# A two-layer decoder on one core: where row statistics, masks and scan inputs are computed

**Profiler page.** The page is one execution under the profiler, slowest core; times in us unless marked ns, Lnnn a source line. Parts: engine busy times, 40 slices in busy tenths (PEclk is TensorE's granted clock), DMA queues, the critical chain, the costliest instruction groups (busy, mean ns, idle before and its releaser), DMA issues. The chain is left out here.

```text
span 741.2 us, 14187 instructions
## 1 busy us (share of the span) xinstructions
PE 649.5 (88%) x4387; PEld 468.0 (63%) x4402; DVE 464.9 (63%) x1246; ACT 444.8 (60%) x1465; POOL 212.7 (29%) x374
## 2 busy tenths in 40 slices
PE   2799999879999999999455599999489989999988
PEld 1567776665466666766343388887356656677688
DVE  4778989970456566655898688888668851112233
ACT  1589998954465665666434399999257754432410
POOL 2334545310012222223211667776012210000000
PEclk9989999978999999999869699999679999999999
DMA  7200000000454765534000000000020000100102
GB/s 206 79 1 2 2 2 2 1 1 1 91 126 99 176 159 125 126 92 105 0 1 0 0 3 2 2 3 1 19 69 1 1 1 16 57 28 28 42 0 57
DMA packets 56240, 32.06 MB, mean 43 GB/s; under 512 B 2290, under 2 KB 54507, under 8 KB 56171
## 3 DMA queue, kind: packets, MB, share of 16 engines
q1 hardware_dynamic: 55451, 30.69, 16.5%
q10 hardware_dynamic: 720, 0.52, 0.2%
HBM read 20.07 MB, written 11.14 MB: 42 GB/s over the span
## 5 line engine op out<-in xcount | busy, mean ns | idle before, releaser
L817 ACT ACTIVATE self_prob<-self_pS,self_mx 128x128 f32<-128x128 f32 x256 | 73.8, 387 | 15.3 <-DVE self_mx L724 13.3
L1126 POOL TENSOR_TENSOR wide_prob<-wide_prob,wide_rec 128x385 f32<-128x385 f32 (+1 forms) x48 | 42.0, 875 | 136.1 <-DVE wide_rec L1078 136.1
L1583 DVE TENSOR_TENSOR eo<-ex_pE,b 64x512 f32 (+1 forms) x32 | 22.0, 689 | 90.3 <-PE ex_pE L1550 90.1
L1565 ACT ACTIVATE ex_hT<-ex_pH,ex_b 128x512 f32<-128x512 f32 x64 | 41.5, 687 | 54.8 <-DVE ex_b L1576 41.4
L1136 ACT ACTIVATE wide_prob<-wide_pS,wide_mx 128x77 f32<-128x77 f32 x256 | 61.1, 349 | 19.3 <-DVE wide_mx L1071 19.0
L577 ACT ACTIVATE cross_prob<-cross_pS,cross_mx 128x77 f32<-128x77 f32 x256 | 63.5, 360 | 10.7 <-DVE cross_mx L489 10.6
L1550 PEld LDWEIGHTS ex_pE<-w,ex_hT 128*128 128x128 f32 x512 | 58.3, 192 | 3.3 <-issue 3.3
L1550 PE MATMUL ex_pE<-w,ex_hT 128*128 128x128 f32 x512 | 58.3, 275 | 0.0
L1539 PE MATMUL ex_pH<-slotsT,w 128*128 (+1 forms) x128 | 56.2, 593 | 1.6 <-PEq L1358 1.6
L724 DVE TENSOR_REDUCE self_mx<-self_pS 128x4 f32<-128x512 f32 x64 | 43.6, 683 | 15.5 <-remote 8.4
L424 PE MATMUL cross_pS<-cross_kmask,cross_qk 128*128 128x308 f32 x128 | 48.3, 461 | 5.8 <-ACT cross_prob L577 5.8
(11 more groups left out here) (250 smaller groups left out, 1599.3 us busy)
## 6 DMA issues: line engine op xcount, KB each, us to landing
wide_mixed<-wide_mixed_hbm SPq DMA_DIRECT2D x16, 576.0 KB, 4.4
wide_mixed_hbm<-wide_made SPq DMA_DIRECT2D x10, 512.0 KB
w<-in_L_ffn_w_dram SPq DMA_DIRECT2D x16, 256.0 KB, 2.8
wide_mixed_hbm<-wide_made SPq DMA_DIRECT2D x6, 384.0 KB
x<-in_x_dram SPq DMA_DIRECT2D x4, 256.0 KB, 4.3
out_dram<-cb_res SPq DMA_DIRECT2D x4, 256.0 KB, 2.3
wide_mixed_hbm<-wide_made SPq DMA_DIRECT2D x6, 128.0 KB
wide_mixed_hbm<-wide_made SPq DMA_DIRECT2D x7, 104.0 KB
```

What stands on the lines that cost most here:

```text
L817: ins = act.activation(prob[:, g, i, :], SC(v)[:, i, :], ACT.Exp, bias=mx[:, g, i:i + 1])
L1126: pool.tensor_tensor(heads(t, g), heads(t, g), rec[:, t % 2, own(g)].unsqueeze(2).broadcast_to([128, HEADS[g], C2]), ALU.mult).then_inc(s. ...
```

**Timings so far.**

| what | value |
|---|---|
| median of 3 runs | 743.22 us (743.09 to 743.47) |
| the profiled execution's own time | 742.94 us |
| its span | 741.2 us |
| mean granted TensorE clock | 0.942 |
| TensorE, VectorE, ScalarE, GpSimd busy | 649.5, 464.9, 444.8, 212.7 us |
| stretch 390 to 430 us: TensorE, VectorE, ScalarE, GpSimd busy | 24.11, 31.64, 17.48, 14.20 us; clock 0.79 |
| stretch 20 to 210 us: the same | 172.18, 133.97, 139.80, 64.51 us; clock 0.94 |

**Task.**

```python
x = x + self_attention(layernorm(x))          # 16 heads of 8, rope, causal
x = x + wide_cross_attention(layernorm(x), ctx)   # 16 heads of 64, mask
x = x + linear_fp8(layernorm(x)) + bias
# scan: g = x@Wg + bg; v = x@Wv + bv; d = x@Wd + bd
x = x + linear_scan(sigmoid(g) * tanh(v), 0.001 + 0.998 * sigmoid(d))
x = x + narrow_cross_attention(layernorm(x), ctx) # 16 heads of 8
x = x + soft_moe(rmsnorm(layernorm(x)))       # 8 experts, 64 slots each
```

**Modification.** Five parts. (1) The opening block loads rows 0 to 3 of x; the other twelve are loaded by the next block, ahead of its other loads. (2) In self attention the statistics of rows 4 to 15 are taken in iteration 1 and not 0, and their chain is spread over iterations 2 and 3. (3) In the linear stage the bias is added to x by GpSimd, independent of the product; the chain of rows 12 to 15 stands one iteration earlier. (4) In the scan ScalarE normalises the rows, GpSimd makes the scan's input, the three products are signalled one by one, and TensorE's order is changed. (5) In cross attention the chains are dealt out over iterations, the last chain covers 8 rows and not 12, and GpSimd's masks of the first three iterations wait for the normalised rows.

```diff
 # opening block
-            for g in range(4):
-                sp.dma_start(m.x[:, 4 * g:4 * g + 4, :], d.x[4 * g:4 * g + 4].rearrange("b t f -> t b f")).then_inc(m.s_x[g], 16)
+            sp.dma_start(m.x[:, 0:4, :], d.x[0:4].rearrange("b t f -> t b f")).then_inc(m.s_x[0], 16)
...
     def loads(sp):
+        for g in range(1, 4):
+            sp.dma_start(m.x[:, 4 * g:4 * g + 4, :], d.x[4 * g:4 * g + 4].rearrange("b t f -> t b f")).then_inc(m.s_x[g], 16)
 # cross attention, VectorE
-                if t == B + 1:
-                    stats_done(dve, m, "cross", AHEAD)
...
-                if t == 1:
-                    for step in range(2):
-                        scale_step(dve, m, B // 2, B, step)
...
-                if t == 1:
-                    for step in range(2, SCALE_STEPS):
-                        scale_step(dve, m, B // 2, B, step)
-                if t == B + 1:
-                    row_scale(dve, m, 0, AHEAD, rms=True)
+                if 2 <= t < 2 + SCALE_STEPS:
+                    scale_step(dve, m, B // 2, B, t - 2)
+                if B // 2 + 5 <= t < B // 2 + 5 + RMS_STEPS // 2:
+                    if t == B // 2 + 5:
+                        stats_done(dve, m, "cross", B // 2)
+                    for step in range(2):
+                        scale_step(dve, m, 0, B // 2, 2 * (t - B // 2 - 5) + step, rms=True)
 # cross attention, GpSimd
+                if t < 3:
+                    wait(pool, s.xn, t + 2)
                 if valid(t):
                     for g in range(NG):
 # self attention, VectorE
-                if t == 2:
-                    for step in range(2):
-                        scale_step(dve, m, 4, B, step)
...
-                if t == 0:
-                    first_stats(dve, m, 4, B)
-                if t == 2:
-                    for step in range(2, SCALE_STEPS):
-                        scale_step(dve, m, 4, B, step)
                 rest(t - 2, 2)
                 top(t - 1, 2)
                 rest(t - 2, 3)
+                if t == 1:
+                    first_stats(dve, m, 4, B)
+                if 2 <= t < 4:
+                    for step in range(2):
+                        scale_step(dve, m, 4, B, 2 * (t - 2) + step)
 # scan, TensorE: transposes, then products, then the transpose of h; each product signals
-                    for i, w in enumerate((m.wg, m.wvs, m.wd)):
-                        ins = pe.matmul(pG[k % 2][:, i, :, :], w[:, :], xnT[:, k % 2, :, :], start=True, stop=True)
-                    ins.then_inc(s.pr, 1)
+                    for i, w in ((2, m.wd), (0, m.wg), (1, m.wvs)):
+                        pe.matmul(pG[k % 2][:, i, :, :], w[:, :], xnT[:, k % 2, :, :], start=True, stop=True).then_inc(s.pr, 1)
 # scan, ScalarE
+            def scan_rows(t):
+                wait(act, s.nb, 1 if t < NS // 2 else 2)
+                wait(act, s.xt, t - 1)
+                for i in range(G):
+                    b = G * t + i
+                    ins = act.activation(xn[:, t % 2, i, :], m.x[:, b, :], ACT.Identity, bias=nb[:, b:b + 1], scale=m.rstd[:, b:b + 1])
+                ins.then_inc(s.xn, 1)
...
+            scan_rows(0)
             for t in range(NS + 1):
+                if t + 1 < NS:
+                    scan_rows(t + 1)
 # linear and scan, GpSimd
-                wait(pool, l.yc, t + 1)
-                wait(pool, l.res, t - 1)
-                pool.tensor_tensor(yb[:, q, :, :], y16[:, q, :, :], m.ffn_bias[:, :].unsqueeze(1).broadcast_to([128, LG, 128]),
-                                   ALU.add).then_inc(l.yb, 1)
+                rows = slice(LG * t, LG * t + LG)
+                wait(pool, l.x8, t + 1)
+                pool.tensor_tensor(m.x[:, rows, :], m.x[:, rows, :], m.ffn_bias[:, :].unsqueeze(1).broadcast_to([128, LG, 128]),
+                                   ALU.add).then_inc(l.xbias, 1)
...
+                wait(pool, s.thg, k + 1)
+                pool.tensor_scalar(th[:, q, 0, :, :], th[:, q, 0, :, :], 1.0, None, ALU.add).then_inc(s.gate, 1)
+                wait(pool, s.gate, k + 1)
+                wait(pool, s.th, k + 1)
+                pool.tensor_tensor(inp[:, q, :, :], th[:, q, 0, :, :], th[:, q, 1, :, :], ALU.mult).then_inc(s.inp, 1)
 # linear and scan, VectorE
-                    scan_rows(0)
-                    scan_rows(1)
+                    shift(0, B // 2)
...
-                if t == 2:
+                if t == 1:
                     row_scale(dve, m, AHEAD, B)
...
-                    wait(dve, l.yb, k + 1)
-                    dve.tensor_tensor(m.x[:, rows, :], m.x[:, rows, :], yb[:, k % 2, :, :], ALU.add).then_inc(l.res, 1)
+                    wait(dve, l.yc, k + 1)
+                    wait(dve, l.xbias, k + 1)
+                    dve.tensor_tensor(m.x[:, rows, :], m.x[:, rows, :], y16[:, k % 2, :, :], ALU.add).then_inc(l.res, 1)
...
+            stats_done(dve, m, "lin", B)
+            row_scale(dve, m, B // 2, B)
+            shift(B // 2, B)
...
-                if t < NS:
-                    scan_rows(t)
-                if t == 2:
-                    stats_done(dve, m, "lin", B)
-                    row_scale(dve, m, B // 2, B)
...
-                    wait(dve, s.th, k + 1)
-                    wait(dve, s.h, k - 1)
-                    dve.scalar_tensor_tensor(out=inp[:, q, :, :], in0=th[:, q, 0, :, :], scalar=1.0, in1=th[:, q, 1, :, :],
-                                             op0=ALU.add, op1=ALU.mult).then_inc(s.inp, 1)
 # route (the stage after cross attention), VectorE
-                            scale_step(dve, m, AHEAD, B, step, rms=True)
+                            scale_step(dve, m, B // 2, B, step, rms=True)
```

More of the change, by code:

```diff
@@ L499, in _ @@
             normalise(dve, m, xn[:, 0, :], 0).then_inc(s.xn, 1)
-            for t in range(N + 1):
+            for t in range(N):
                 v = NG * (t - 1)
-                if t == B + 1:
-                    stats_done(dve, m, "cross", AHEAD)
                 if valid(t - 3):
@@ L644, in self_attention, with _ @@
         N = B + 6
+        @block.sync
+        def _(sp):
+            loads(sp)
         @block.tensor
@@ L772, in _ @@
             stats_done(dve, m, "self", B)
-        @block.sync
-        def _(sp):
-            loads(sp)
         @block.gpsimd
@@ L1178, in linear_and_scan @@
 def linear_and_scan(nc, ctx, m):
-    l = Sems(nc, ctx, "lin", "x8 xb xt xtc y yc yb res")
-    s = Sems(nc, ctx, "scan", "xn xt xtc pr thd th inp a h ht res")
+    l = Sems(nc, ctx, "lin", "x8 xb xt xtc y yc xbias res")
+    s = Sems(nc, ctx, "scan", "nb xn xt xtc pr thd thg th gate inp a h ht res")
     LG, G = 4, 2
@@ L1195, in linear_and_scan @@
         x8, xb, xbT = sb("x8", [128, 2, LG, 128], FP8), sb("xb", [128, 2, LG, 128], BF16), sb("xbT", [128, 2, LG, 128], BF16)
-        y16, yb = sb("y16", [128, 2, LG, 128], F16), sb("yb", [128, 2, LG, 128])
+        y16 = sb("y16", [128, 2, LG, 128], F16)
         xn, xnT = sb("xn", [128, 2, G, 128]), sb("xnT", [128, 2, G, 128])
@@ L1199, in linear_and_scan @@
         inp, a, h = sb("inp", [128, 2, G, 128]), sb("a", [128, 2, G, 128]), sb("h", [128, 2, G, 128])
+        nb = sb("nb", [128, B])
         pX, pH = [pb(f"pX{i}", [128, 4, 128]) for i in range(2)], [pb(f"pH{i}", [128, 4, 128]) for i in range(2)]
@@ L1224, in _ @@
             for t in range(NS + 3):
+                if t < NS:
+                    wait(pe, s.xn, t + 1)
+                    wait(pe, s.xtc, t - 1)
+                    for i in range(G):
+                        ins = pe.transpose(pX[t % 2][:, i, :], xn[:, t % 2, i, :], m.ident[:, :])
+                    ins.then_inc(s.xt, 1)
+                k = t - 1
+                if inside(k, NS):
+                    if k == 0:
+                        pe.wait_ge(l.xtc, LS)
+                    wait(pe, s.xtc, k + 1)
+                    wait(pe, s.th, k - 1)
+                    for i, w in ((2, m.wd), (0, m.wg), (1, m.wvs)):
+                        pe.matmul(pG[k % 2][:, i, :, :], w[:, :], xnT[:, k % 2, :, :], start=True, stop=True).then_inc(s.pr, 1)
                 k = t - 3
@@ L1259, in _ @@
                     wait(act, l.y, t)
-                    wait(act, l.yb, t - 2)
+                    wait(act, l.res, t - 2)
                     act.activation(y16[:, q, :, :], pY[q][:, :, :], ACT.Copy).then_inc(l.yc, 1)
+            scan_rows(0)
             for t in range(NS + 1):
+                if t + 1 < NS:
+                    scan_rows(t + 1)
                 if t < NS:
                     wait(act, s.xt, t + 1)
-                    wait(act, s.pr, t - 1)
+                    wait(act, s.pr, 3 * (t - 1))
                     act.activation(xnT[:, t % 2, :, :], pX[t % 2][:, 0:G, :], ACT.Copy).then_inc(s.xtc, 1)
@@ L1269, in _ @@
                 if inside(k, NS):
-                    wait(act, s.pr, k + 1)
-                    wait(act, s.inp, k - 1)
+                    wait(act, s.pr, 3 * k + 1)
                     wait(act, s.a, k - 1)
```

(35 more changed lines are left out.)

**After the run.** The kernel now needs 1.6% less time.

The changed kernel took 730.27 us (median of 4, 728.85 to 732.79) against 743.15 us (740.86 to 743.47): ratio 0.9837, 95% interval 0.9803 to 0.9871, or about 12.9 us less. The profiled executions differ by 12.1 us in span (741.2 and 729.1).

What follows compares the result with a forecast made beforehand. The kernel was taken as a row of stages on one core, where time saved at a stage's opening or close is saved at the end. 2.5 + 6 + 4 + 3 = 15.5 us, less a little, gave 729 us (722 to 737).

Steps and rivals of the forecast that it cites:

- Opening of cross attention: Cross attention's start: a 2.51 us normalisation and 2.95 us chain step, unblocked, fall below 0.4 each; 4 us after later masks.
- the two operations of the forecast: Cross attention's opening: a normalisation of 2.51 us and a small chain step of 2.95 us, each below 0.4 once unblocked.
- End of cross attention: Cross attention's end: TensorE's 6.59 us wait for the 12-row chain goes, the dealt 8-row chain costs some; 3 us net.
- about half of that back: Cross attention's end: the 8-row chain in four full iterations returns about half of the 6.59 us wait saved.
- Linear and scan: Linear and scan stage: 3 us from shorter scan iterations and 3 us from an earlier first scan input, together 6 us.
- both terms: Linear and scan: 3 us over eight shorter iterations, and 3 us from the bias no longer standing before the sum.
- the new limit: Scan iterations: with 0.42 and 0.59 us off VectorE, ScalarE and TensorE set the pace at about 2.2 to 2.4 us.
- The earlier start: Linear stage: the bias no longer stands between product and sum, so the first scan input comes earlier; 3 us.
- Opening, forecast 2.5 us: Kernel start: loading a quarter of x first removes most of VectorE's 1.82 us idle; statistics move one iteration on; 2.5 us.
- some slack: Self attention: the 2.41 us of statistics of rows 4 to 15 move one iteration on, where VectorE has room.
- The way to end slower: GpSimd blocks VectorE at eight dealt chain pieces, 2.67 us each, 21 us: about 749 us; chance of slower 0.04.
- an allowance of a little over 1 us: Whole kernel: a little taken off the 15.5 us sum for waits not seen, giving 729 us.

**Why the prediction was right, and where its terms were not.**

The forecast was 729 us from a sum of 15.5 us; measured were 730.27 us and 12.9 us. The main cause of the gain is narrow cross attention: with that part of the change alone the kernel took 735.62 us against 742.56, 6.9 us less. Next is the linear and scan stage: alone 740.06 us against 743.69, 3.6 us less. The new order of loads alone took 741.86 us against 742.56, not separable from nothing. The moved statistics and the dealing of the first chain of cross attention were not run alone.

**Opening of cross attention, forecast 4 us: right in size, the mechanism right in part.** The forecast read a normalisation of 2.51 us and a chain step of 2.95 us as VectorE held up by GpSimd's masks. At the fourth normalisation the changed kernel is 7.6 us ahead (11.1 us after the start of the stage, 18.75 before); the chain steps dealt over the next four iterations give 2.8 us back, so at the eighth it is 4.8 us ahead (39.5 us, 44.3 before). Taking away, in the kernel with the cross attention part alone, only the waits that keep the masks behind the rows brought the 2.50 us normalisation back; it made the stage 1.8 us longer in the trace, and the kernel took 738.97 us and not 735.62. The remainder came without these waits, from the chain that stood in iteration 1: it stood in front of the maxima for which ScalarE waited 6.31 us and, behind it, TensorE 5.79 us. The line of ScalarE, kernel before:

```profile
422.48 0.97 ACT L577 ACTIVATE cross_prob<-cross_pS,cross_mx 128x77 f32<-128x77 f32 x4 [6.31 <-DVE cross_mx L489]
```

The forecast had of this chain only the step held up by masks, not the chain in the way; how much of the remainder was that hold-up and how much the chain's own work, no run separates. The pause also went with a lower clock. Windows of the kernel before, then of the kernel after, both 10 to 20 us into the stage (third number from the right: granted clock):

```profile
418.40:423.40 5.00, 0.00 (x0) 0.00 (x0) 4.33 (x5) 0.92 (x5) 3.49 (x6) 0.86 0.00 0
423.40:428.40 5.00, 4.80 (x23) 3.59 (x24) 3.97 (x13) 4.15 (x17) 0.00 (x0) 0.50 0.01 3
```

```profile
414.40:419.40 5.00, 5.00 (x59) 4.15 (x58) 3.76 (x8) 5.00 (x22) 4.35 (x9) 1.00 0.02 5
419.40:424.40 5.00, 3.60 (x35) 2.53 (x34) 4.90 (x19) 3.53 (x15) 3.84 (x8) 1.00 0.00 0
```

Before, TensorE had no matmul for 5 us and then ran at 0.50, the 1.2 GHz level; after, it has work throughout and runs at 2.4 GHz. The Trainium skill, page "SBUF — State Buffer", section "Who interferes with whom", says that VectorE and GpSimd share a pair of ports under an exclusive lock, taken by two-port modes and, against a reading GpSimd operation, by VectorE operations with two SBUF inputs. The trace agrees: the step held for 2.95 us was of that second kind. The page has the lock held for one instruction, and here the traces show both: the two operations of the forecast ended only with the fourth of four masks in a row, but most normalisations beside masks ended with the one mask, of about 0.7 us, that was running. From the kernel before:

```profile
432.72 2.69 POOL L564 TENSOR_TENSOR cross_kmask<-ck,headmask_s 128x308 f32<-128x308 f32 x4
433.56 0.61 DVE L157 TENSOR_SCALAR cross_xn<-x,mv,rstd 128x128 f32<-128x128 f32 x1
```

The masks run to 435.41 us, the normalisation is done at 434.17. What makes VectorE wait for one mask or for four is open.

**End of cross attention, forecast 3 us net: the failed step inside this stage.** The forecast said that the dealt chain costs "about half of that back" of some 6 us saved, which was TensorE's wait of 6.59 us for the chain of 12 rows. It cost nearly all. Timeline of the kernel after, VectorE, the normalisations of iterations 2 to 7:

```profile
415.54 0.33 DVE L157 TENSOR_SCALAR cross_xn<-x,mv,rstd 128x128 f32<-128x128 f32 x1
...
422.92 0.61 DVE L157 TENSOR_SCALAR cross_xn<-x,mv,rstd 128x128 f32<-128x128 f32 x1
...
429.84 0.60 DVE L157 TENSOR_SCALAR cross_xn<-x,mv,rstd 128x128 f32<-128x128 f32 x1
...
436.87 0.60 DVE L157 TENSOR_SCALAR cross_xn<-x,mv,rstd 128x128 f32<-128x128 f32 x1
...
443.89 0.60 DVE L157 TENSOR_SCALAR cross_xn<-x,mv,rstd 128x128 f32<-128x128 f32 x1
...
450.31 0.61 DVE L157 TENSOR_SCALAR cross_xn<-x,mv,rstd 128x128 f32<-128x128 f32 x1
```

An iteration without a piece takes 6.42 us (443.89 to 450.31); with one step of the first chain 7.38, 6.92, 7.03 and 7.02, so the four steps cost 2.7 us (2.8 against the same iterations of the kernel before). The first iteration with two steps of the last chain takes 8.11 us, 1.7 more. VectorE's own work for these two steps is 1.6 us, the small operations at their usual 0.17 us: nothing held them up, and nothing hid them either. From the eighth normalisation to the route stage the changed kernel is only 0.4 us shorter (81.9 us, before 82.3). With the last chain left whole, and TensorE waiting 6.60 us for it again, the stage was 122.1 us long against 121.9 with it dealt out. What dealing out did bring came behind the stage, where the forecast had nothing: the clock was back at its upper level 3 to 4 us sooner, and the route's opening took 11.8 us and not 12.9. Between the medians of these two kernels, 735.62 and 736.58 us, the runs cannot decide.

**Linear and scan, forecast 6 us, measured 3.1 us in the trace and 3.6 us between medians with this part alone: both terms too large, and the new limit misplaced.** The forecast took "about 2.8 us" for an iteration of before; six scans in a row start 13.0 us apart, 2.6 us each. It took ScalarE and TensorE for the new limit, at 2.2 to 2.4 us; it was GpSimd at 2.39, by its three operations of 0.57, 0.85 and 0.73 us. With the input made by VectorE again the period fell to 2.13 us and the stage to 41.9 us from 43.8. So the five periods gave 1.0 us and not 3 over eight. The earlier start gave 1.8 us and not 3 (first scan 22.1 us into the stage, before 23.9). At the end the chain took 3.6 us and not 3.1, with a 0.62 us step beside a GpSimd operation, and the lighter tail gave back 0.9. The Trainium skill, page "Perfetto Trace Analysis", section "Optimizing Scalar/DVE Operations", warns that moving work between GpSimd and VectorE may not help, as they share a port; the trace agrees, scans in pairs took 0.89 us beside GpSimd's work and 0.74 us without.

**Opening, forecast 2.5 us: not found.** The failed step is that VectorE "has some slack" one iteration on for the statistics of rows 4 to 15. With the statistics moved row 1 comes 4.1 us after row 0 and not 6.5, but in iteration 1 their 2.40 us stand before the normalisation of row 2, and by row 3 the lead is gone: row 3 starts 26.3 and 26.0 us after row 0 in the two traces with them moved, and 25.3 to 26.9 us in the six without. Self attention took 121.9 and 120.3 us with them moved, 120.6 to 122.4 without. Whether moving them costs something stays open; that it gives 2 us or more there is not borne out. The new order of loads does take away idle time before the first normalisation, 1.82 us to 0.59 in the pair of profiles, but the old order alone varies between 1.13 and 1.82 us over five traces.

**The way to end slower** was that each dealt piece would be held up by the masks for 2.67 us. The pieces stand at the end of an iteration, behind the masks, and those that could be measured cost 0.5 to 1.7 us each: dear, but not that.

That the total came within 1.3 us is luck in good part, as errors cancelled: 2.6 us too much for the end of cross attention, about 3 for the scan and 2 for the opening, against 1.5 us in the route stage and 0.8 more in the opening of cross attention, 1.7 us in combine and 0.6 before the linear stage that are in the pair of traces and not shown to be the change's, and an allowance of a little over 1 us.

**What to carry to other kernels.**

When a small VectorE operation takes seven times its usual time, look at what GpSimd ran in that time, and try to move the long GpSimd run behind the short operation: here two lines were worth 1.8 us of the stage and 3.3 us between medians. A chain dealt out over iterations in which VectorE has no room cost there about what it saved at the stage's end; count the period with and without a piece. Before work goes to an idle engine, add up all that this engine would do in one period: GpSimd, 29% busy over the kernel before, became the limit of the scan. And compare a stage with the same stage in other traces that leave it untouched before a difference of under 2 us is explained.

**What the runs showed of the hardware.**

A VectorE operation that meets a row of four GpSimd operations (2.67 us) can be held until the fourth is done: a normalisation took 2.50 and 2.51 us and a chain step 2.95. But most normalisations that met such a row took 0.60 or 0.61 us and ended with the one operation that was running; what decides is not known. The hold-up goes both ways: GpSimd's 0.40 us operation took 0.57 us beside VectorE's scans. On GpSimd the one-operation `tensor_scalar` written in place took 0.85 us where the two-operation form into another tile took 0.40 alone; why was not tried. The last stage, with the same code in all eight kernels, lasted 17.6 us in three traces and 19.2 to 19.3 in five, where the granted clock was at its lower level for 3 to 4 us; what decides which is open.
